# A four-layer cross-attention kernel on one core: the last attention's three-term score product stacked into one contraction by DMA

**Profiler page.** How to read it: one execution, slowest core, us unless ns; L and a number is a source line. 1 busy time by engine, 2 the same in 40 slices (tenths; PEclk the granted TensorE clock), 3 DMA queues, 4 the chain that set the end, 5 groups by cost and what they waited for, 6 DMA issues and landing times. The chain is left out here.

```text
span 5708.9 us, 130027 instructions
## 1 busy us (share of the span) xinstructions
PE 5092.9 (89%) x38469; PEld 4719.6 (83%) x38469; DVE 3661.9 (64%) x10398; ACT 3281.0 (57%) x9219; POOL 1177.2 (21%) x836
## 2 busy tenths in 40 slices
PE   2899999999999876999997979999997989999999
PEld 1788888888888776888886869999997978899988
DVE  3666666666666565566666657787876655555555
ACT  3566666666666544444444447777775346666665
POOL 0333333333333200222221012222221000000000
PEclk9999999999999988999998979999998999999999
DMA  4333333333333321212212122222221111111111
GB/s 141 105 103 105 103 105 103 105 103 105 103 105 103 97 75 38 64 49 51 51 50 56 47 83 74 72 75 73 74 76 51 36 42 44 42 43 42 41 43 32
DMA packets 335184, 414.72 MB, mean 73 GB/s; under 512 B 109398, under 2 KB 318544, under 8 KB 335056
## 3 DMA queue, kind: packets, MB, share of 16 engines
q1 hardware_dynamic: 335056, 413.09, 25.9%
HBM read 234.25 MB, written 127.56 MB: 63 GB/s over the span
## 5 line engine op out<-in xcount | busy, mean ns | idle before, releaser
L464 PE MATMUL a_ps<-a_values,a_probsT 121*100 121x64 f32 (+2 forms) x10240 | 1183.1, 245 | 95.0 <-DVE a_probsT L665 75.0
L464 PEld LDWEIGHTS a_ps<-a_values,a_probsT 121*100 121x100 f32 (+1 forms) x10240 | 1099.7, 169 | 188.8 <-DVE a_probsT L665 107.3
L769 ACT ACTIVATE a_scores<-a_scores,a_expbias 100x361 f32<-100x361 f32 (+1 forms) x2048 | 1115.2, 546 | 178.6 <-DVE a_expbias L658 95.8
L449 PE MATMUL a_ps<-w_ident,a_scores 100*121 100x100 f32 (+1 forms) x5120 | 860.1, 266 | 6.2 <-ACT a_scores L769 3.4
L449 PEld LDWEIGHTS a_ps<-w_ident,a_scores 100*121 100x121 f32 (+1 forms) x5120 | 779.1, 186 | 36.4 <-ACT a_scores L769 20.2
L644 DVE CUSTOM_DVE_ANT_0 a_scores<-a_ps,a_mask 100x361 f32<-100x361 f32 x1024 | 543.5, 531 | 250.7 <-PE a_ps L433 201.3
L942 POOL TENSOR_TENSOR a_src_lo<-a_src,a_src_hi 128x724 fp32r<-128x724 f32 (+1 forms) x128 | 193.3, 1510 | 1996.9 <-ACT a_src_hi L874 1996.8
L880 ACT COPY a_probsT<-a_ps 121x300 f32<-121x300 f32 (+1 forms) x1024 | 374.1, 365 | 389.3 <-PE a_ps L449 385.1
L927 POOL TENSOR_TENSOR a_scores<-a_scores,w_cmask 100x1444 f32<-100x1444 f32 x128 | 385.9, 3015 | 946.1 <-DMA a_scores<-relpos_skew 944.5
L665 DVE COPY a_probsT<-a_ps 121x300 f32<-121x300 f32 (+1 forms) x1024 | 422.4, 412 | 222.8 <-PE a_ps L449 222.5
L310 PE MATMUL a_ps<-a_src_hi,w_wk_hi 128*128 128x362 f32 x896 | 333.2, 372 | 161.0 <-DVE a_kstack L595 137.8
(11 more groups left out here) (251 smaller groups left out, 12395.2 us busy)
## 6 DMA issues: line engine op xcount, KB each, us to landing
relpos_skew<-a_relpos SPq DMA_DIRECT2D x128, 718.8 KB
a_scores<-relpos_skew SPq DMA_DIRECT2D x128, 564.1 KB
a_src<-in_ctxT SPq DMA_DIRECT2D x96, 361.0 KB, 3.2
a_rope_swapped<-a_rope_raw SPq DMA_DIRECT2D x512, 50.0 KB
a_ctx_v<-in_ctxT SPq DMA_DIRECT2D x64, 361.0 KB, 3.1
a_rope_kswapped<-a_rope_kraw SPq DMA_DIRECT2D x256, 50.0 KB
a_rope_kswapped<-a_rope_kraw SPq DMA_DIRECT2D x256, 45.1 KB
attn_out<-a_yout SPq DMA_DIRECT2D x96, 100.0 KB
```

Of the source, the lines that this page charges most:

```text
L449: mm = pe.transpose(ptb[i % 2][0:cn, t * T:(t + 1) * T], S[wpar][:, i, c0:c0 + cn], W["ident"][0:T, 0:T])
L464: mm = pe.matmul(out, PT[i % 2][0:cn, t * T:(t + 1) * T], v, start=(t == 0), stop=(t == last))
L769: act.activation(s, s, ACT.Exp, bias=nb[wpar][:, i:i + 1], scale=1.0, accum_out=sums[wpar][:, i:i + 1]).then_inc(probs.sem, 1)
```

**Starting point.**

| what | value |
|---|---|
| time, median of 3 runs | 5708.93 us (5705.79 to 5712.2) |
| the profiled execution | 5710.66 us, its span 5708.9 us |
| busy over the span | PE 5092.9 us (89%), DVE 3661.9 us (64%), ACT 3281.0 us (57%), POOL 1177.2 us (21%) |
| score products of the last attention | from 4685.2 to 5686.7 us |
| 4900 to 5500 us, in the last attention | PE busy 561.13 us, DVE 353.97 us, ACT 374.25 us; granted clock 0.97 |
| the same stretch, longest waits of PE | 37.3 us in 38 waits at L464 for DVE's copy of the transposed probabilities, L665 |
| loads in the page's list of DMA issues | 361.0 KB of context lands 3.2 us after issue |
| DMA over the span | 414.72 MB, mean 73 GB/s; 41 to 42 GB/s in the last attention |

**Task.**

```python
def _L3_xattn_ref(x, kv, wq, wk, wv, wo, bo, gq, gkv):
    xn, kvn = rmsnorm(x, gq), rmsnorm(kv, gkv)
    q = (xn @ wq.T).reshape(B, S, 16, 16)
    k = (kvn @ wk.T).reshape(B, K, 16, 16)
    v = (kvn @ wv.T).reshape(B, K, 16, 16)
    scores = jnp.einsum('bshd,bkhd->bhsk', q, k) * 16 ** (-0.5)
    attn = jax.nn.softmax(scores, axis=-1)
    o = jnp.einsum('bhsk,bkhd->bshd', attn, v).reshape(B, S, 256)
    return xn + (o @ wo.T + bo)
```

**Patch.** Only the last attention changes. Projection weights are no longer doubled, so a unit has one 128-row product group for queries and one for keys. ScalarE and VectorE write plain high and low tiles of 128 rows (8 heads of 16). DMAs then build the operands of the scores: for each pair of heads a stack of 96 rows, key rows high, low, high, against query rows high, high, low, with zeros in the rows of the other head of the pair. The 12 key DMAs go from SBUF to SBUF (32 rows each). The queries are written three times into a DRAM scratch whose pitch puts the two heads of a pair into different columns, and come back in one DMA of 96 rows. Each head is then scored by one product over 96 rows. The first head of a unit waits for that query DMA, and each pair for its three key DMAs. The evacuation of queries and keys on VectorE moves behind the copy of the even head's probabilities.

```diff
@@ -89,6 +89,9 @@

 W_N, W_A, W_W, W_O = (-1, UNITS - 2), (0, UNITS - 1), (1, UNITS), (2, UNITS + 1)
 A_FULL = 4
+R3 = 96
+QPITCH = 1000
+QGROUP = 16 * QPITCH - T

...
@@ -124,8 +127,8 @@
           {"Q": [2], "V": [2], "W": [1], "K": [1], "T": [1]},
           {"Q_sum": 3, "K_sum": 5, "Q_hi": 4, "K_hi": 6, "Q_lo": 5, "K_lo": 6, "split": 7}),
     Layer(3, 16, C, WIDE,
-          {(0, 0): "QK", (1, 1): "K", (2, 0): "V", (4, 1): "T", (5, 1): "W"},
-          {"Q": [0], "K": [1, 2], "V": [0, 2], "T": [2], "W": [2]}, {"split": 4}),
+          {(0, 0): "QK", (2, 0): "V", (4, 1): "T", (5, 1): "W"},
+          {"Q": [0], "K": [1], "V": [0], "T": [2], "W": [2]}, {"split": 4}),
 ]

...
@@ -192,10 +195,10 @@

         rsb, cosr, sinr = sb("rs", [P, C]), sb("cos_rs", [P, C]), sb("sin_rs", [P, C])
     if n == 3:
-        Kst = [sb(f"kstack{p}", [P, 2, CE], F32R) for p in range(2)]
-        khi = sb("k_hi", [P, 2, C], F32R)
-        Qh = [sb(f"q_hi{p}", [P, UH, T], F32R) for p in range(2)]
-        Ql = [sb(f"q_lo{p}", [P, UH, T], F32R) for p in range(2)]
+        Kst = [sb(f"kstack{p}", [R3, 4, CE], F32R) for p in range(2)]
+        Qst = [sb(f"qstack{p}", [R3, 4, 2, T], F32R) for p in range(2)]
+        khi, klo = sb("k_hi", [P, CE], F32R), sb("k_lo", [P, CE], F32R)
+        qhi, qlo = sb("q_hi", [P, T], F32R), sb("q_lo", [P, T], F32R)
     if n >= 2:

...
@@ -257,8 +260,11 @@
         m_in = [nc.alloc_semaphore(f"a{n}_mask{p}") for p in range(2)]
         rsv_in = nc.alloc_semaphore(f"a{n}_rs_values_in")
     if n == 3:
-        khi3 = sig("khi", W_N, 2)
+        khi3 = sig("khi", W_N, 1)
         qhi3 = sig("qhi", W_N, 1)
+        q_out, q_in = sig("q_rows_out", W_N, 3, 16), sig("q_stack_in", W_N, 1, 16)
+        k_in = [sig(f"k_stack{m}_in", W_N, 3, 16) for m in range(4)]
+        cleared_rows = nc.alloc_semaphore("a3_q_rows_cleared")

     parts = [(i, part) for i in range(UH) for part in range(2)]
...
@@ -319,10 +325,9 @@
             if k == "Q":
                 pe.wait_ge(batch_sem["xT_in"], 16 * nbatch + 16)
                 if n == 3:
-                    for t in range(2):
-                        for kk in range(KT):
-                            mm = pe.matmul(out[:, t * T:(t + 1) * T], W["wq"][:, kk, (2 * npar + t) * P:(2 * npar + t + 1) * P],
-                                           xT[:, kk, :], start=(kk == 0), stop=(kk == KT - 1))
+                    for kk in range(KT):
+                        mm = pe.matmul(out[:, 0:T], W["wq"][:, kk, npar * P:(npar + 1) * P], xT[:, kk, :],
+                                       start=(kk == 0), stop=(kk == KT - 1))
                 else:
                     for t in range(4):
...
@@ -426,11 +431,10 @@
                 mm = pe.matmul(out, Ql[par][:, i, :], Kst[par][:, kv, :], start=False, stop=True)
             if n == 3:
                 if i == 0:
-                    pe.wait_ge(done["Q"].sem, done["Q"].at(u - 1))
-                if i % 4 == 0:
-                    pe.wait_ge(done["K"].sem, done["K"].at(u - 1, i // 4))
-                pe.matmul(out, Qh[par][:, i, :], Kst[par][:, i // 4, :], start=True, stop=False)
-                mm = pe.matmul(out, Ql[par][:, i, :], Kst[par][:, i // 4, :], start=False, stop=True)
+                    pe.wait_ge(q_in.sem, q_in.at(u - 1))
+                if i % 2 == 0:
+                    pe.wait_ge(k_in[i // 2].sem, k_in[i // 2].at(u - 1))
+                mm = pe.matmul(out, Qst[par][:, i // 2, i % 2, :], Kst[par][:, i // 2, :], start=True, stop=True)
             mm.then_inc(ac_mm.sem, 1)

...
@@ -596,16 +600,15 @@
                                   Kst[npar][64:128, 2 * i + 1, :].bitcast(F32), ALU.subtract).then_inc(done["K"].sem, 1)
             if k == "K" and n == 3:

-                dve.wait_ge(khi3.sem, khi3.at(u, i))
-                dve.scalar_tensor_tensor(Kst[npar][:, i, 0:C], khi[:, i, :].bitcast(F32), W["neg"][:, 0:1], src[:, 0:C],
-                                         ALU.mult, ALU.add).then_inc(done["K"].sem, 1)
+                dve.wait_ge(khi3.sem, khi3.at(u))
+                for stack in k_in:
+                    dve.wait_ge(stack.sem, stack.at(u - 1))
+                dve.tensor_tensor(klo[:, 0:C], src[:, 0:C], khi[:, 0:C].bitcast(F32), ALU.subtract).then_inc(done["K"].sem, 1)
             if k == "Q" and n == 3:
                 dve.wait_ge(qhi3.sem, qhi3.at(u))
-                for a in range(4):
-                    rr = slice(32 * a, 32 * a + 32)
-                    ins = dve.scalar_tensor_tensor(Ql[npar][rr, a:UH:4, :], src[rr, 0:2 * T].rearrange("p (t q) -> p t q", t=2), 0.25,
-                                                   Qh[npar][rr, a:UH:4, :].bitcast(F32), ALU.mult, ALU.subtract)
-                ins.then_inc(done["Q"].sem, 1)
+                dve.wait_ge(q_out.sem, q_out.at(u - 1))
+                dve.scalar_tensor_tensor(qlo[:, :], src[:, 0:T], 0.25, qhi[:, :].bitcast(F32),
+                                         ALU.mult, ALU.subtract).then_inc(done["Q"].sem, 1)
             if k in "QK" and n in (1, 2):
                 dve.wait_ge(raw_out[k].sem, raw_out[k].at(u))
...
@@ -694,11 +697,12 @@
             for p in range(2):
                 dve.memset(Ql[p][:, :, :].bitcast(F32), 0.0)
         if n == 3:
-            for p in range(2):
-                dve.memset(Qh[p][:, :, :].bitcast(F32), 0.0)
-                dve.memset(Ql[p][:, :, :].bitcast(F32), 0.0)
+            dve.memset(Kst[1][:, :, :].bitcast(F32), 0.0)
+            for part in (khi, klo):
+                dve.memset(part[:, C:CE].bitcast(F32), 0.0)
         if n >= 2:
             dve.memset(cV[:, :, C:CE + 2], 0.0)
+        if n == 2:
             for p in range(2):
                 dve.memset(Kst[p][:, :, C:CE].bitcast(F32), 0.0)
         if n == 1:
@@ -712,7 +716,7 @@

             for m in uses[i, part] + (uses[i, 0] if part else []):
                 k = order[m][0]
-                late = n == 0 and k == "K" and m in uses[i, 0]
+                late = (n == 0 and k == "K" or n == 3 and k in "QK") and m in uses[i, 0]
                 if runs(AUX_WINDOW[k], u) and late == (m not in uses[i, part]):
                     evacuate(u, j, par, m)
...
@@ -781,19 +785,18 @@
                 act.copy(Kst[npar][0:64, 2 * i, :], src[0:64, 0:CE])
                 act.copy(Kst[npar][64:128, 2 * i + 1, :], src[64:128, 0:CE]).then_inc(khi_done.sem, 1)
             if k == "K" and n == 3:
-                act.wait_ge(aux_mm["K"].sem, aux_mm["K"].at(u, i))
-
-                act.wait_ge(done["K"].sem, done["K"].at(u - 1, i))
-                if i == 0:
-                    act.wait_ge(ac_mm.sem, ac_mm.at(u - 1))
-                act.copy(khi[:, i, :], src[:, 0:C]).then_inc(khi3.sem, 1)
+                act.wait_ge(aux_mm["K"].sem, aux_mm["K"].at(u))
+
+                act.wait_ge(done["K"].sem, done["K"].at(u - 1))
+                for stack in k_in:
+                    act.wait_ge(stack.sem, stack.at(u - 1))
+                act.copy(khi[:, 0:C], src[:, 0:C]).then_inc(khi3.sem, 1)
             if k == "Q" and n == 3:
                 act.wait_ge(aux_mm["Q"].sem, aux_mm["Q"].at(u))
-                act.wait_ge(ac_mm.sem, ac_mm.at(u - 1))
-                for a in range(4):
-                    rr = slice(32 * a, 32 * a + 32)
-                    ins = act.activation(Qh[npar][rr, a:UH:4, :], src[rr, 0:2 * T].rearrange("p (t q) -> p t q", t=2), ACT.Copy, scale=0.25)
-                ins.then_inc(qhi3.sem, 1)
+
+                act.wait_ge(done["Q"].sem, done["Q"].at(u - 1))
+                act.wait_ge(q_out.sem, q_out.at(u - 1))
+                act.activation(qhi[:, :], src[:, 0:T], ACT.Copy, scale=0.25).then_inc(qhi3.sem, 1)
             if k in "QK" and n in (1, 2):

...
@@ -1018,6 +1021,9 @@
                     sp.dma_start(rsv[:, :], rsv_src(0)).then_inc(rsv_in, 16)
                 if n == 2:
                     sp.dma_start(rsb[:, :], rs_src(0, P)).then_inc(rsb_in, 16)
+                if n == 3:
+                    sp.dma_start(io["qscr"], Kst[1][:, :, :].bitcast(F32).rearrange("p m c -> p (m c)")[:, 0:QPITCH]).then_inc(cleared_rows, 16)
+                    sp.wait_ge(cleared_rows, 16)
             if isinstance(u, int) and u == 1 and io["ahead"]:
                 io["ahead"].issue(sp)
...
@@ -1060,6 +1066,31 @@

                     sp.wait_ge(tables, 2 * j + 2)
                     sp.dma_start(rsb[:, :], rs_next).then_inc(rsb_in, 16)
+            if n == 3 and runs(W_N, u):
+
+                def query_rows(s, full):
+                    at = bass.AP(tensor=io["qscr"].tensor, offset=io["qscr"].offset + 2 * s * QGROUP, ap=[[2 * T, 4], [QPITCH, 32], [1, T]])
+                    return sp.dma_start(at, full[:, :].bitcast(F32))
+
+                sp.wait_ge(q_in.sem, q_in.at(u - 1))
+                sp.sem_inc(sp_gate, 1)
+                sp.wait_ge(qhi3.sem, qhi3.at(u))
+                for s in (0, 1):
+                    query_rows(s, qhi).then_inc(q_out.sem, 16)
+                sp.wait_ge(ac_mm.sem, ac_mm.at(u - 1))
```

(30 more changed lines are left out.)

**Estimate beforehand.** TensorE bounds the kernel before the change; afterwards SP's DMA chain sets the unit at about 14.5 us instead of 15.9, saving some 85 us of 5709 over 62 units. Forecast 5625 us, range 5560 to 5705.

**Effect.** Change in run time: +2.8%.

| kernel | time, median | ratio to before, 95% interval |
|---|---|---|
| before | 5707.36 us | |
| after | 5867.74 us (5866.28 to 5873.73) | 1.0279 (1.0264 to 1.0295) |

What follows compares the result with a forecast made beforehand.

Steps and rivals of the forecast that it cites:

- TensorE's part: Last attention: TensorE's work falls about 2.8 us a unit, alone giving 12.5 us a unit and about 5495 us.
- SP's chain: Last attention: serial DMAs on the SP queue, ending before the next unit's first score, set the unit at about 14.5 us.
- the landing of the query read: End of each unit's DMA chain: 300 KB land about 2.8 us after issue, judged by a 361 KB load's 3.2 us.
- the head of the chain: From a unit's first score until its high keys are ready for the key DMAs: about 2.8 us.
- The issues themselves: SP's issue costs: about 0.6 us per SBUF-to-SBUF key DMA of 32 rows, 0.3 to 0.4 us for other DMAs.
- its saving: Over 62 units of the last attention, about 1.4 us each, some 85 us of 5709.
- The clock: TensorE idles at each unit's start, which may lower its clock there; no size given.
- The rival outcome: Small rows in query DMAs and a lower clock stretch the unit to 16.6 us, about 5755 us; slower 0.11.

**Why the prediction was wrong.**

**Main cause of the outcome.** The chain of DMAs from one unit's first score to the next unit's first score takes 18.0 us, more than the 15.7 us that a unit took before. A unit's first score waits for the query read, the one DMA of 300 KB that brings the query rows back from DRAM; that read goes out 12.2 us behind the score before it, last of 16 DMAs, and lands 5.7 us later. With all these DMAs left out the kernel took 5472 us, with them 5868 us.

**What was right: TensorE's part.** The forecast was that without the DMAs a unit takes 12.5 us and the kernel about 5495 us. Measured with the DMAs left out: 12.0 us and 5472 us, 4.1% faster than before. It was also right that TensorE would then wait and SP's chain set the unit.

**The step that failed: the landing of the query read.** The prediction let its 300 KB land 2.8 us after issue, scaled from a 361 KB context load that took 3.2 us. It takes 5.4 us in even and 6.1 us in odd units. The bytes were the wrong measure. The read's source is written as 6 groups of 16 rows, and with the same bytes from 96 rows at one pitch it landed after 3.25 us and the kernel took 5710 us, 157 us less. (That kernel computes other scores: the groups are what shifts the two heads of a pair into different columns.) That alone is the difference between a slower kernel and an unchanged one (ratio 1.0012). So some 2.5 us of the 2.9 us missing come from the pattern, the rest from the scaling by bytes.

**A second term too small: the head of the chain.** The prediction had the high keys ready, and so the first key copy issued, 2.8 us behind the first score, about 3.6 us in even units with their two loads. It was 3.8 us in the odd unit looked at and 4.1 us in the even one. Behind its wait TensorE runs at a granted clock of 0.50: the six key products took 1.87 us, 0.3 us each, where 0.17 us each had been reckoned. The issues themselves were priced right: from the first key copy to the read's issue 8.3 us were forecast and 8.2 to 8.3 us measured. So the read goes out 12.3 us behind the first score in even and 12.1 us in odd units, where 11.9 us and 11.1 us had been reckoned, 0.7 us late on average.

**The sum.** Reckoned: 14.5 us a unit. The landing adds 5.7 - 2.8 = 2.9 us, the head 0.7 us: 18.1 us, and 18.0 us were measured. Over 63.9 units the excess of 3.5 us is 224 us. The first unit has no work to hide its chain behind, and its first score comes 13 us later than before, which the prediction left out. Together 237 us of the 243 us between forecast (5625 us) and result. The prediction also took 15.9 us for a unit before where 15.7 us were measured from first to last score, which made its saving about 8 us too large; that covers the rest.

**The clock.** The prediction said that TensorE's waits might lower its clock and put nothing in the sum for it; its price is in the 0.7 us at the head. The granted clock of the last attention fell from 0.97 to 0.75, and in a unit that begins at half clock (granted 0.50, 1.2 GHz) the first score product took 0.62 us instead of 0.39. What of the loss lies inside the wait can cost nothing; the part in front of the query and key copies is in the chain. When TensorE was given useless score products in place of part of the wait, the clock rose to 0.83 and the kernel became 30 us faster, 5838 us. That is a part of the clock's price; no run shows the whole of it.

**The rival outcome.** The prediction's way to a slower kernel was small rows in the query DMAs and a low clock, a unit of 16.6 us and 5755 us. The direction, the DMA and the clock were right, but the size was too mild, and it was the grouping of the read's rows, not their smallness, that cost: rows of the same size at one pitch landed 2.1 us sooner. The landing was taken from a plainer DMA and the head of the chain was priced without TensorE's low clock, and in a serial chain such errors add up.

**What a mere order does.** With the same DMAs, the query read ahead of six of the twelve key copies, the kernel took 5675 us, 0.6% faster than before the change. So the idea of one product per head can pay; the order of the queue alone was enough to turn its sign. With the even pitch on top the kernel took 5559 us, but with other scores; whether the two heads' columns can be kept apart at an even pitch no run shows.

**What to carry to other kernels.**

When engine writes are replaced by DMAs in a software pipeline, look for the loop: where the operand's first use in one stage comes ahead of the work that makes the next operand, all issues and the last landing add up serially and must be shorter than the stage. Price each DMA by a row with the same access pattern, not the same bytes, and issue the one with the longest landing as soon as its inputs allow. Where an engine's work follows its own wait, price it by rows at the clock it has there. A gain on the engine that was the bottleneck (3.7 us a unit here) counts only up to the next chain.

**What the runs showed of the hardware.**

The query read moves at about a third of the DMA engines. In front of the first unit of the last attention it is issued at 4692.40 us, and the last DMA issued behind it, a mask load, at 4693.29 us. The windows view 3.2 us later, and then that of the run with one pitch, where the same read is issued at 4686.40 us:

```profile
4696.50:4697.00 0.50, 0.00 (x0) 0.00 (x0) 0.00 (x0) 0.00 (x0) 0.00 (x0) 0.50 0.37 136
```

```profile
4688.50:4689.00 0.50, 0.00 (x0) 0.00 (x0) 0.00 (x0) 0.00 (x0) 0.00 (x0) 0.50 0.94 315
```

A busy share of 0.37 is what 6 of 16 engines give (0.375); the half microseconds before and after it have 0.40 and 0.31. At one pitch the share reached 0.94, with a mask load beside the read. The Trainium skill, page "DMA: Bandwidth & Descriptors", section "Why a DMA increments its semaphore by 16 and not by 1", says that the number of engines for a copy is the largest one up to 16 that divides the outermost dimension of both its access patterns; for 6 groups against 96 partitions that is 6, and for 96 rows at one pitch 16. The trace agrees: 0.31 to 0.40 busy with the first, and 3.25 us to landing instead of 5.37 with the second.

SP spends 0.6 us on issuing a copy of 32 rows from SBUF to SBUF, the same on a query write of 50 KB in 4 groups, 0.8 us on the read in 6 groups and 0.5 us on the same read at one pitch. For the read, the pattern costs issue time as well.

What stands behind that slow read on the queue is slow too. A small key copy issued right behind it landed after 5.07 us, where the median was 1.9 us; right behind the read at one pitch such a copy landed after 3.06 us. A value load of 361 KB behind the slow read landed after 5.8 us (median), after 3.1 us before the change.

More matmuls can make a kernel faster: doubled score products raised the granted clock from 0.75 to 0.83 and took 30 us off.
